# Second expert pass: one pair of row tiles loaded in two parts instead of eight

### What does this kernel compute?

```python
def _L0_ffn_ref(tokens, gate_w, expert_w, expert_b):
    logits = jnp.einsum('bsh,eh->bse', tokens, gate_w)
    weights = jax.nn.softmax(logits, axis=-1)
    top2_w, top2_idx = jax.lax.top_k(weights, 2)
    ...
    y = jax.nn.relu(jnp.einsum('nh,edh->ned', flat, expert_w) + expert_b[None, :, :])
    sel = jnp.take_along_axis(y, flat_idx[:, :, None], axis=1)
    out = jnp.sum(sel * flat_w[:, :, None], axis=1)
    return out.reshape(b, s, h)
x = x + _L0_xattn_ref(ctx_1024, _layernorm(x, axis=-1), ...)
x = x + _L0_ffn_ref(_layernorm(x, axis=-1), ...)
```

### What was edited?

In the first trip of the second pass the loads of pairs 0 to 7 were in two parts: the right part (columns 256 to 519, 132 KB for a tile) two pairs ahead of the left part (columns 0 to 255, 128 KB for a tile), and pairs 8 to 11 were whole rows (260 KB for a tile). Now only pair 0 is in two parts, its left part comes after the load of pair 1, and pairs 1 to 11 are whole rows. VectorE's wait for a left part, which follows the same constant, remains for pair 0 alone. The first trip's issues by SyncE go from 40 to 26, and the bytes are the same.

```diff
-SPLIT_PAIRS, PART_LAG = 8, 2
+SPLIT_PAIRS, PART_LAG = 1, 1
...
                     for j in range(PAIRS):
                         sp.wait_ge(s_put[j], put_count(1, 0, j))
-                    for j in range(SPLIT_PAIRS + PART_LAG):
+                    for j in range(PAIRS):
                         if j < SPLIT_PAIRS:
                             load_part(j, D, FULL, s_in[j])
-                        if j >= PART_LAG:
+                        else:
+                            load_part(j, 0, FULL, s_in[j])
+                        if 0 <= j - PART_LAG < SPLIT_PAIRS:
                             load_part(j - PART_LAG, 0, D, s_part[j - PART_LAG])
-                    for j in range(SPLIT_PAIRS, PAIRS):
-                        load_part(j, 0, FULL, s_in[j])
```

### What does the profiler show before the change?

One profiled execution on the slowest core, in us unless ns is written; L12 is line 12 of the kernel. 1 busy time (PEld: TensorE's weight loads), 2 busy tenths in 40 slices (PEclk: granted clock), 3 DMA queues, 4 the chain that ended last, 5 costly groups with the idle time before them and its releaser, 6 DMA issues.

```text
span 837.1 us, 20807 instructions
## 1 busy us (share of the span) xinstructions
PE 742.7 (89%) x5457; PEld 653.5 (78%) x5458; DVE 671.0 (80%) x2291; ACT 587.2 (70%) x1683; POOL 578.9 (69%) x774
## 2 busy tenths in 40 slices
PE   8999999999999999999998988987875699999740
PEld 5887888888778888888885887987773699998730
DVE  6999999999999999999997787877872466765530
ACT  5998999999889999999983555655551466666420
POOL 6585777777677766766665477777775567777775
PEclk9999999999999999999999999999998999999985
DMA  7797799999999888422311899999985999999521
GB/s 234 168 258 215 211 277 280 304 290 290 278 302 294 270 280 260 121 96 96 102 52 66 254 321 325 312 316 323 311 279 204 293 400 404 406 387 307 170 101 75
DMA packets 132879, 207.76 MB, mean 248 GB/s; under 512 B 34975, under 2 KB 67231, under 8 KB 132791
## 3 DMA queue, kind: packets, MB, share of 16 engines
q1 hardware_dynamic: 103719, 123.43, 45.0%
q0 software_dynamic: 28784, 83.02, 32.4%
q10 hardware_dynamic: 288, 0.27, 0.1%
HBM read 93.14 MB, written 109.33 MB: 242 GB/s over the span
## 4 chain that ended last, share of the span: by engine, by line
PE 31%; DVE 22%; issue 15%; POOL 12%; DMA 10%; SPq 4%; ACT 4%; POOLq 0%; DVEq 0%; ACTq 0%
POOL out_rows L728 7%; PE ps_q L807 5%; DMA we<-row_in 4%; DVE y L1287 3%; DVE scaled L1274 3%; DMA row_in<-bins 2%; PE ps_att L775 2%; DVE st L1177 2%; DMA bins<-row_in,put_at 2%; PE ps_mg L829 2%; POOL bins L728 2%; DVE att L1254 2%; DVE kv L1260 2%; SPq L539 2%; PE ps_mg L795 2%
## 5 line engine op out<-in xcount | busy, mean ns | idle before, releaser
L700 POOL DMA_INDIRECT bins<-rows x128 | 129.2, 1010 | 69.9 <-POOL rows L691 47.9
L728 POOL DMA_INDIRECT out_rows<-y,put_at x135 | 130.7, 968 | 56.7 <-issue 34.0
L728 POOL DMA_INDIRECT bins<-row_in,put_at x135 | 130.9, 970 | 53.5 <-issue 46.5
L807 PE MATMUL ps_q<-h_t,wq 128*128 128x256 f32 x512 | 131.9, 380 | 3.3 <-ACT h_t L1055 3.3
L807 PEld LDWEIGHTS ps_q<-h_t,wq 128*128 128x128 f32 x512 | 91.6, 189 | 17.6 <-ACT h_t L1055 5.1
L1177 DVE BATCH_NORM_STATS2 st<-y 128x6 f32<-128x512 f32 x128 | 89.7, 702 | 6.0 <-DMA y<-in_x 3.8
L928 PE MATMUL ps_q<-we_head,row_head 128*128 x288 | 88.0, 306 | 4.5 <-DVE row_rest L1467 4.4
L587 POOL TENSOR_TENSOR c_rest<-c_sb,c_head 128x240 fp32r<-128x240 f32 x64 | 47.3, 739 | 60.2 <-DVE y L1287 57.8
L675 POOL TENSOR_TENSOR y<-y,beta_sb 128x512 f32<-128x512 f32 x64 | 84.7, 1323 | 0.8 <-DVE y L1287 0.8
L1125 ACT ACTIVATE ps_q<-ps_q,row_in 128x256 f32<-128x256 f32 x128 | 52.0, 444 | 42.2 <-PE ps_q L930 42.2
L930 PE MATMUL ps_q<-we,row_head 128*128 x288 | 81.6, 283 | 0.0
(11 more groups left out here) (216 smaller groups left out, 2326.4 us busy)
## 6 DMA issues: line engine op xcount, KB each, us to landing
bins<-zeros SPq DMA_DIRECT2D x35, 1024.0 KB, 4.6
row_in<-bins SPq DMA_DIRECT2D x120, 260.0 KB
row_in<-bins SPq DMA_DIRECT2D x150, 132.0 KB, 2.0
y<-in_x SPq DMA_DIRECT2D x64, 256.0 KB, 3.4
c_sb<-in_ctx_t SPq DMA_DIRECT2D x64, 120.0 KB
we<-in_we_t SPq DMA_DIRECT2D x8, 512.0 KB, 5.1
we<-be_dram POOLq DMA_DIRECT2D x8, 512.0 KB, 8.5
we<-row_in POOLq DMA_DIRECT2D x8, 512.0 KB, 7.5
```

The lines of the kernel that those rows point to most:

```text
L700: pool.indirect_dma_start(out=bins[0], in_=r[:, t, :], out_offset=bass.IndirectOffsetOnAxis(ap=r[:, t, POS_COL:POS_COL + 1].bitcast(I32), ...
L728: pool.indirect_dma_start(out=bins[1] if k == 0 else out, in_=row_in[:, t, :] if k == 0 else y[:, t, :], out_offset=bass.IndirectOffsetOnA ...
L807: mm = pe.matmul(ps_q[dc][:, 0:S], wq[:, c, dc * P:(dc + 1) * P], h_t[:, c, :, :], start=(c == 0), stop=(c == KC - 1))
```

### What were the times without the change?

| what | before |
|---|---|
| time, median of three | 840.09 us |
| profiled execution: span | 837.1 us |
| last put of the first pass issued | 641.30 us |
| first put of the second pass issued | 651.41 us |
| last put of the second pass issued | 828.71 us |
| PE busy in the span | 742.7 us (89%) |
| DVE busy | 671.0 us (80%) |
| ACT busy | 587.2 us (70%) |
| POOL busy | 578.9 us (69%) |

### What was expected?

GpSimd's saturated puts were taken to bound the second pass. Closing gaps of 1.15 and 3.78 us saves 4.9 us, less 0.5 us for pair 1's later start: 4.4 us net, 835.7 us, range 832.8 to 839.2 us.

### Faster or slower?

The edit hardly moved the run time (-0.39%).

The kernel after took 836.76 us (median of 10 runs, 835.05 to 839.49), the kernel before 840.15 us beside it. The ratio is 0.9961 with a 95% interval of 0.9946 to 0.9975, so the change is worth 3.3 us, between 2.1 and 4.5 us. The profiled execution has a span of 834.4 us, against 837.1 us.

A forecast was written before the change was run, and what follows sets the result against it.

The forecast's parts named there:

- GpSimd's row of puts sets the end: Second pass: once GpSimd is saturated at one put each 1.25 us, a gap before a put carries to the end one for one.
- The late gaps: Head of the second pass: GpSimd's gaps of 1.15 and 3.78 us close as pair 8's load comes in time, 4.9 us.
- small packets: Head loads: half loads, beside the 32 issues before pair 8's, held DMA to 264 GB/s, against 404 with whole rows.
- The early delay: Start of the second pass: 512 KB of left halves come before pair 2's transposes; pair 1 starts later, charged 0.5 us.
- The rival by which it would have been slower: Second pass's head: 512 KB delay pairs 1 and 2 by 1.9 us, large gap stays, 842 us; no chance of its own.
- The main term: Head of the second pass: closing the gaps of 1.15 and 3.78 us in GpSimd's puts saves 4.9 us.

### Why was the prediction right, and which of its terms were off?

The forecast was 835.7 us with a range of 832.8 to 839.2 us; the kernel took 836.76 us, 3.3 us less than before by the ratio, where 4.4 us had been forecast. "Faster by over 0.3%" had a chance of 0.70; the measured 0.39% lies above that, but its interval (0.25 to 0.54%) reaches below.

The main cause is that SyncE issues 14 loads fewer at the head of the second pass, so that pair 8's rows no longer come late: gaps of 5.1 us in GpSimd's puts are gone. Of that 2.8 us in one traced execution and 1.5 us in another are paid back, because pair 2's rows now come late and with them pair 1's put.

**GpSimd's row of puts sets the end, and a gap in it is carried to the end.** Right. From the second pass's first put to its last, less the gaps beyond 0.30 us, it takes 170.5 to 170.7 us in twelve of thirteen traces (134 steps of 1.27 us) and 171.0 us in the other, whatever the loads do. The profiled execution's change is the change of the first put and the gaps: +0.4 us and -2.8 us.

**The late gaps close because pair 8's load is no longer late.** Right, and this is the main cause of the gain. Gaps of 1.15, 0.21 and 3.78 us beyond the ordinary are gone, 5.1 us together. The largest followed TensorE's wait of 3.61 us for pair 8's rows; that of 1.15 us followed a wait of 1.16 us for pair 4's, which the forecast did not name. Neither wait is there now. The reason is the number of issues, each 0.53 us of SyncE's time. With 14 loads of 64 bytes added to the new kernel, which bring the 14 issues back and leave the bytes in whole rows, the gain was gone (840.24 us), though the gaps then stood at pairs 1 and 2. With the old small parts kept but the left ones issued by ScalarE, 836.74 us was reached, and the gap of 3.78 us did not appear. Issue by issue, 132 KB each 0.53 us is 249 GB/s. The old head moved 264 GB/s, of which the loads were 212 (2.12 MB in 10 us) and GpSimd's puts the rest. Whole rows could be asked for at 490 GB/s; the new head moved 366 GB/s, of which 338 were loads, where the forecast had reckoned with 300. The forecast named small packets beside the issues as a cause of the 264 GB/s. The runs give them little: with small parts in the order of whole rows, and as many issues, the two last puts lie 187.3 us apart, with whole rows and tiny loads 186.9 us. Only with the engines full (a share of 0.99, the left parts issued by ScalarE) did small packets show in the rate, 319 against 366 GB/s.

**The early delay, charged with 0.5 us.** This term was mis-sized. The gap in front of pair 1's put grew by 2.36 us in the profiled execution (1.57 to 3.93 us), and by 1.27 us in a second one (to 2.84 us), and the first put came 0.40 and 0.25 us later: 2.8 and 1.5 us in all, where 0.5 us had been charged. Two things are in it. First, pair 2's rows, which TensorE must transpose before it multiplies pair 1, land later, being whole and standing behind pair 0's left part: TensorE waits 1.96 and 1.45 us for them in the two executions. The forecast had seen the 512 KB of left halves of pairs 1 and 2 ahead of that step but set them off against pair 0's left part moving up in the order. That was a misreading of the order: before, no left part stood ahead of pair 2's load, so pair 0's left part moving up is 256 KB more in front of it. Up to and with pair 2's rows SyncE now asks for 1560 KB in eight issues, where it asked for 792 KB in six. Second, in one of the two executions TensorE's granted clock fell behind that wait (0.83 in the stretch; pair 1's products took 2.36 us instead of 1.27), 1.1 us more. The forecast had no price for that; it was there in one trace of two.

**The rival by which it would have been slower (the bytes hold the head, the early delay is carried and the late gap stays).** Its first half was right, with 1.3 to 2.4 us carried; its second half was wrong, since the late gap was made by issues and not by bytes.

The main term was sized well (4.9 us forecast, 5.1 us measured). That the time came out within 1.1 us of the forecast is partly luck: in the two traces of the new kernel the last puts of the passes came 2.3 and 2.8 us closer together, against 4.4 us forecast.

What the runs add is that the parts were a loss altogether. Loading three pairs in parts took the growth of the early gap away (1.52 us) and put gaps of 2.53 and 2.47 us behind it, 838.79 us in all; two pairs in parts, with idle matmuls, took 838.34 us; none in parts 834.74 and 834.98 us. With more parts the engines moved less from the start: in the 6 us that begin 2 us after the first load's issue it was 254 GB/s with eight pairs in parts, 271 with three, 278 with two, 305 and 281 with one, and 343 and 341 with none. That the short loads leave the engines without work there is argued and not shown: their busy share was 0.94 with eight pairs in parts and 0.99 with none, and no run changed the first two issues alone. With no parts, dividing the first issues between two engines raised the rate to 399 GB/s and changed nothing in the time (834.25 us), since pair 0's rows then landed 0.7 us later.

### What carries over to other kernels?

When one engine issues the loads at the head of a stage, divide the bytes of a load by the time between two issues: if that is under what the DMA engines can move, splitting a load to have its urgent half sooner can delay everything behind it (here 249 GB/s asked for by halves, against 404 GB/s moved in the middle of the pass). Before a gap is credited as removed, find the load that becomes the late one next, and check what TensorE does after the wait. Where a saturated row of equal steps sets the end, the sum of the gaps ahead of it is the whole account, and it can be read from one timeline of one engine.

### What did the runs show of the hardware that was not expected?

- A second issuing engine does not shorten a full queue: ScalarE's 128 KB loads took 7.3 us to land at the median, SyncE's in the kernel before 2.8 us, in the same stretch.
- One issuer of whole rows asks for 490 GB/s, and the head moved 341 to 343 GB/s; with two issuers of the same loads it moved 399 GB/s, without a gain in time.
- The same kernel had a granted clock of 0.83 in one execution's 650 to 660 us and 1.00 in another's, after waits of 1.96 and 1.45 us. Eight idle matmuls in that wait gave 1.00 in the one trace taken; in the kernel with two pairs in parts they stood in the same place, and the clock fell to 0.84 behind a later wait of 1.78 us.
- Fourteen added loads of 64 bytes cost the kernel as much (840.24 us) as 14 loads divided in two with the bytes unchanged (840.15 and 839.56 us).
